# One weight matrix loaded early into two idle buffers, and the last weight groups threaded between the first transposes

## The chip, the cores and the metric

The kernel runs on one Trainium2 chip, on all 8 of its cores. The cores run the same program, each on its own 4096 x 1024 sequence, and exchange nothing. The metric is the device time of the slowest core in microseconds (us); lower is better.

## The reference

One transformer layer in preln form: a Fourier-domain linear attention, and then a mixture of experts. Both parts read a layer norm of their input and add to it.

```python
q = x @ Wq.T; k = x @ Wk.T; v = x @ Wv.T          # x normalised, D = 1024
mem = cumsum(fft(k) * fft(v), over the sequence)
x = x + ifft(mem * conj(fft(q))).real
...
xf = layernorm(x)
shared = silu(xf @ sw_gate) * (xf @ sw_up) @ sw_down
w = top-2 of softmax(xf @ gate_w), normalised, over 8 experts
y = x + shared + sum_e w[e] * (silu(xf @ ew_gate[e]) * (xf @ ew_up[e]) @ ew_down[e])
```

## The kernel before

A core works through its sequence in 8 chunks of 512 tokens. For each chunk it runs attention and then 9 experts, the shared one first. The attention of the next chunk is cut into 108 fragments (`attn_fragments`), which are put between the matmul groups of the experts; that of the first chunk has no experts to hide behind and runs before them.

Ahead of all this the kernel folds the Fourier transform into the weights. For each of Wq, Wk and Wv it multiplies the transposed weight with the real and with the imaginary part of the transform (`c_re`, which lies in the buffer HU at that time, and `c_im`, in PROD). That makes 16 groups for each weight (`m_group`: 2 halves, 8 column blocks `dm`). A group is a chain of 8 matmuls of 128x512 on TensorE (line 218), and then one copy on ScalarE from the PSUM bank to the matrix M (line 346). Three banks (PC, PD, PE2, shown as PE) are used in turn.

A weight goes through the slots 5 and 6 of SLOTS, a ring of 7 slots of 1 MB (bf16) which later holds the expert weights. There is room there for one of the three. `w_dma(0)` loads Wq. `prefetch_until(5)` loads the first five pieces of the shared expert's weights (swg, swu, the first half of swd) into the slots 0 to 4. `w_dma(1)` loads Wk once all groups on Wq have read the slots, and `w_dma(2)` loads Wv once those on Wk have.

All these loads convert fp32 to bf16 on the way, and are issued by GpSimd (POOL) in the order of the program. An instruction that waits on POOL holds up all behind it. The sync engine (SP) issues the other DMAs, also in order: the constants, 8 tiles of x, and then one store for each weight piece (`wsc<-SLOTS`), which saves the converted piece to HBM for the later chunks and waits for that piece's landing.

Semaphores matter for the change. `key_to_sem` gives a POOL DMA that writes no slot the semaphore `d_gw`. `emit` makes every DMA wait until the DMA before it on the same semaphore has landed.

Of the first chunk's fragments, those numbered 0 to 13 are the layer norm of four token tiles in two pairs: statistics (VectorE), Ln and Exp (ScalarE, lines 238 and 241), the normalised tile (VectorE, line 252), and a transposition of each tile by 8 matmuls (TensorE, line 261) with 8 copies into XLNTA (ScalarE, line 268). Fragments 14 and 15 are empty. Fragment 16 is `spec_chainA(0)`, three chains on XLNTA with matrices of Wk and Wq; fragment 17 is `spec_chainB(0)`, the first to use those of Wv. The program before runs the fragments 0 to 16, then all 16 groups on Wv (`wv_groups`), then the rest. XLNTA and XLNTB (1 MB each) are not used before the first transposition; XLNTB is first written by the second layer norm of the chunk.

Of the kernel before, what the change touches and what calls it, by code (L numbers as in the profile page):

```python
# [15 lines left out]
D = 1024  # L16
S = 4096
NBIN = 512
# [42 lines left out]
def _build():  # L61
# [4 lines left out]
    w_dr = [nc.dram_tensor(nm, [D, D], F32, kind="ExternalInput")  # L66
            for nm in ("wq", "wk", "wv")]
# [17 lines left out]
    XLNTA = sbuf("XLNTA", [128, 8 * TC], BF16)  # L85
    XLNTB = sbuf("XLNTB", [128, 8 * TC], BF16)
# [3 lines left out]
    PROD = sbuf("PROD", [128, 8 * TC], BF16)  # L90
# [6 lines left out]
    HU = sbuf("HU", [128, 8 * TC], BF16)  # L97
    SSB = sbuf("SSB", [128, TC], BF16)
    SLOTS = sbuf("SLOTS", [128, NSLOT * 4096], BF16)
# [38 lines left out]
    def key_to_sem(eng, wkeys):  # L138
        for k in wkeys:
            if k.startswith("slot"):  # L140
                return ("dsl" if eng == "gpsimd" else "hsl") + k[4:]
        if eng == "gpsimd":
            return "d_gw"
        for k in wkeys:
            if k.startswith("X"):
                return f"d_x{int(k[1:]) % 4}"
            if k.startswith("ydone"):
                return f"d_y{int(k[5:]) % 2}"
        for k in wkeys:
            if k.startswith("scr"):  # L150
                return "d_s"
            if k in ("ident", "zerot", "a_inv", "b_inv", "xlnta", "xlntb"):
                return "d_c"
        return "d_w"
# [6 lines left out]
    def emit(eng, fn, reads=(), writes=(), inc=False, extra_waits=(), dma_sem=None):  # L161
        idx = len(ops[eng])
        waits = list(extra_waits)

        def need_edge(tok):
            return tok[0] != eng or eng != "tensor"

        for k in reads:
            e = res.get(k)
            if e and e["w"] is not None and need_edge(e["w"]):  # L170
                waits.append(e["w"])
        for k in writes:
            e = res.get(k)
            if e:
                if e["w"] is not None and need_edge(e["w"]):
                    waits.append(e["w"])
                for t in e["r"]:
                    if need_edge(t):
                        waits.append(t)
        if dma_sem is not None:  # L180
            if dma_ordinal[dma_sem] > 0:
                waits.append(("dma", dma_sem, 16 * dma_ordinal[dma_sem]))
            dma_ordinal[dma_sem] += 1
            ops[eng].append([fn, waits, 16, dma_sem, 16 * dma_ordinal[dma_sem]])
        else:
            ops[eng].append([fn, waits, 1 if inc else 0, None, 0])
        tok = (eng, idx)
        for k in reads:
            if k in const_keys:
                continue  # L190
            res.setdefault(k, {"w": None, "r": []})["r"].append(tok)
        for k in writes:
            res[k] = {"w": tok, "r": []}
        return tok

    def dma(eng, out_ap, in_ap, reads=(), writes=(), extra_waits=()):
        return emit(eng, lambda e, o=out_ap, i=in_ap: e.dma_start(out=o, in_=i),
                    reads=reads, writes=writes, extra_waits=extra_waits,
                    dma_sem=key_to_sem(eng, writes))
# [11 lines left out]
    def chain512(bank_ap, bank_key, parts, reads=None, extra_waits=()):  # L211
        n = len(parts)
        for k, pt in enumerate(parts):
            l_, r_ = pt[0], pt[1]
            rk = pt[2] if len(pt) > 2 else reads
            emit("tensor",
                 lambda e, o=bank_ap, l=l_, r=r_, st=(k == 0), sp=(k == n - 1):
                 e.matmul(o, l, r, start=st, stop=sp),  # L218
                 reads=rk, writes=(bank_key,) if k == 0 else (),
                 inc=(k == n - 1),  # L220
                 extra_waits=extra_waits if k == 0 else ())
# [58 lines left out]
    for nm in ("ident", "zerot", "a_inv", "b_inv"):  # L280
        dst = {"ident": IDENT, "zerot": ZEROT,
               "a_inv": AINV, "b_inv": BINV}[nm]
        dma("sync", dst[:, :], cst_d[nm][:, :], writes=(nm,))
    dma("sync", HU[:, :], cst_d["c_re"][:, :],
        writes=tuple(f"hu{k}" for k in range(8)))
    dma("sync", PROD[:, :], cst_d["c_im"][:, :],
        writes=tuple(f"prod{k}" for k in range(8)))
# [14 lines left out]
    def gran_src_fp32(eg, kind):  # L302
        e = eg % NEXP
        half, which = kind % 2, kind // 2
        if e == 0:
            t = sw_dr[which]
            apx = t[half * 512:(half + 1) * 512, :]
        else:
            t = ew_dr[which]
            apx = t[e - 1, half * 512:(half + 1) * 512, :]  # L310
        return apx.rearrange("(k p) f -> p k f", p=128)
# [3 lines left out]
    def prefetch_until(gmax):  # L315
        while gran_next[0] < min(gmax, total_gran):
            g = gran_next[0]
            sl = g % NSLOT
            gk = g % (NEXP * 6)
            slot_view = SLOTS[:, sl * 4096:(sl + 1) * 4096]  # L320
            if g < NEXP * 6:
                dma("gpsimd", slot_view.rearrange("p (k f) -> p k f", f=D),
                    gran_src_fp32(g // 6, g % 6), writes=(f"slot{sl}",))
                dma("sync", wsc_d[gk, :, :], slot_view,
                    reads=(f"slot{sl}",), writes=(f"scr{gk}",))
            else:
                dma("sync", slot_view, wsc_d[gk, :, :],
                    reads=(f"scr{gk}",), writes=(f"slot{sl}",))
            gran_next[0] += 1
# [1 line left out]
    CH_BANKS = [(PC[:, :], "pc"), (PD[:, :], "pd"), (PE2[:, :], "pe")]  # L331
    mb_state = [0]

    def m_group(wi, half, dm):
        def f():
            msb = M_sb[wi * 2 + half]
            bank_ap, bank_key = CH_BANKS[mb_state[0] % 3]
            mb_state[0] += 1
            parts = [(SLOTS[:, 5 * 4096 + k * D + dm * 128: 5 * 4096 + k * D + (dm + 1) * 128],
                      (HU if half == 0 else PROD)[:, k * NBIN:(k + 1) * NBIN],  # L340
                      ("slot5", "slot6", (f"hu{k}" if half == 0 else f"prod{k}")))
                     for k in range(8)]
            chain512(bank_ap, bank_key, parts)
            emit("scalar",
                 lambda e, o=msb[:, dm * NBIN:(dm + 1) * NBIN], i=bank_ap:
                 e.copy(out=o, in_=i),
                 reads=(bank_key,), writes=(f"m{wi * 2 + half}_",), inc=True)
        return f

    def w_dma(wi):  # L350
        dst = SLOTS[:, 5 * 4096: 7 * 4096].rearrange("p (k d) -> p k d", d=D)
        src = w_dr[wi][:, :].rearrange("(k p) d -> p k d", p=128)
        dma("gpsimd", dst, src, writes=("slot5", "slot6"))

    wv_groups = []
    if PLVL >= 2:
        w_dma(0)
        prefetch_until(5)
        for half in range(2):
            for dm in range(8):  # L360
                m_group(0, half, dm)()
        w_dma(1)
        for half in range(2):
            for dm in range(8):
                m_group(1, half, dm)()
        w_dma(2)
        wv_groups = [m_group(2, half, dm) for half in range(2) for dm in range(8)]
    for i in range(6):
        const_keys.add(f"m{i}_")

# [238 lines left out]

    if PLVL >= 3:  # L610
        fr = attn_fragments(0)
        for u in fr[0:16]:
            if u:
                u()
        fr[16]()
        for g in wv_groups:
            g()
        for u in fr[17:]:
            if u:
                u()  # L620
    else:
        for g in wv_groups:
            g()

    expert_global = 0
    for c in range(NCH):
# [15 lines left out]
        for e_i in range(NEXP):  # L642
# [3 lines left out]
            for fm in range(8):  # L646
# [5 lines left out]
                for which, bank_ap, bkey, skA, skB in (  # L652
                        (0, hbank, hkey, s_gA, s_gB),
                        (1, ubank, ukey, s_uA, s_uB)):
                    parts = []
# [18 lines left out]
            for tl in range(NTT):  # L674
                acc = PA if tl % 2 == 0 else PB
                akeys = ("pa0", "pa1") if tl % 2 == 0 else ("pb0", "pb1")
                for dh in range(2):
                    parts = []
# [26 lines left out]
        while frag_i[0] < len(frags):  # L705
            u = frags[frag_i[0]]
# [10 lines left out]
    for eng in ("tensor", "vector", "scalar", "gpsimd"):  # L717
        cnt = 0
        p = []
# [83 lines left out]
```

How the kernel before makes its waits and increments, by code:

```python
            def _go(eng):  # L749
                last = {}
                for fn, waits, inc_n, dsem, _dcnt in ops[eng_name]:
                    for t in waits:
                        snm, val = resolve(t)
                        if val > last.get(snm, 0):
                            eng.wait_ge(sem_handles[snm], val)
                            last[snm] = val
                    instr = fn(eng)
                    if dsem is not None:
                        instr.then_inc(sem_handles[dsem], 16)
                    elif inc_n:
                        instr.then_inc(sem_handles[eng_sems[eng_name]], inc_n)
```

## Time and profile before

| | us |
|---|---|
| median of 3 runs | 3895.39 |
| lowest | 3894.96 |
| the profiled execution, its time | 3894.18 |
| the span of its slowest core (core 1) | 3892.6 |
| the spans of its 8 cores | 3861.0 to 3892.6 |

The profiled execution is 1.2 us below the median, and its span 1.6 us below its own time. The times in the rows below count from the first instruction of core 1. All rows are of that core.

### The profile page before, as it was taken

The page shows a single profiled execution, that of the slowest core. Times are in us where ns is not written, and L with a number is a line of the kernel's source. Part 1 is how long each engine was busy: PE and PEld are TensorE (multiplying, and loading weights), DVE is VectorE, ACT ScalarE, POOL GpSimd, SP SyncE. Part 2 cuts the span into 40 slices and gives each one's busy share as a digit, 9 for nine tenths or more (in the row PEclk, how much of TensorE's full clock was granted, in tenths as well). Part 3 has the DMA queues.
Part 4 walks back from the last instruction along what each step waited for, and adds up shares of the span by engine and source line. Part 5 has one row for each costly group of instructions (what it writes and reads, how often), then busy time and mean ns, then how long its engine had stood idle before and what let it go on. Part 6 is the DMA issues. An engine that isn't in the chain of part 4 may idle for free.

```text
span 3892.6 us, 48529 instructions; the slowest of 8 cores (3861.0 to 3892.6 us)
## 1 busy us (share of the span) xinstructions
PE 3598.6 (92%) x17024; PEld 1630.4 (42%) x17024; DVE 1177.2 (30%) x1784; ACT 725.8 (19%) x1472; POOL 401.6 (10%) x374
## 2 busy tenths in 40 slices
PE   3778797889999999999999999999999999999999
PEld 1333342344444444444444444444444444444444
DVE  0063232232332323332333323333233322322222
ACT  1222110122111311122111311122111311121110
POOL 0000000002300032002300032001210032000000
PEclk8789898999999999999999999999999999999999
DMA  9227989982333433343333433344233432333342
GB/s 212 50 44 145 195 187 203 198 252 90 127 130 139 165 130 130 130 173 130 130 130 130 173 130 129 131 147 157 109 130 150 175 119 119 130 152 152 130 162 109
DMA packets 105196, 556.96 MB, mean 143 GB/s; under 512 B 10112, under 2 KB 10240, under 8 KB 49152
## 3 DMA queue, kind: packets, MB, share of 16 engines
q1 hardware_dynamic: 72288, 490.93, 32.9%
q0 software_dynamic: 32672, 62.93, 11.4%
q8 instruction: 142, 2.33, 0.2%
q14 instruction: 94, 0.77, 0.1%
HBM read 543.36 MB, written 73.40 MB: 158 GB/s over the span
## 4 chain that ended last, share of the span: by engine, by line
PE 86%; DMA 8%; DVE 3%; issue 2%; ACT 1%; DVEq 0%; POOL 0%; ACTq 0%; POOLq 0%; SPq 0%
PE PB L218 36%; PE PA L218 36%; DMA SLOTS<-ewu 6%; PE PD L218 5%; PE PC L218 5%; PE PE L218 4%; DVE X L693 1%; DMA SLOTS<-wk 1%; PE PTR L261 1%; DMA HU<-c_re 0%; DVE X L273 0%; DMA AINV<-a_inv 0%; ACT L572 0%; ACT XLNTB L268 0%; ACT XLNTA L268 0%
## 5 line engine op out<-in xcount | busy, mean ns | idle before, releaser
L218 PE MATMUL PA<-XLNTB,SLOTS 128*128 128x512 bf16 x4608 | 1057.8, 382 | 169.8 <-DMA SLOTS<-ewu 84.7
L218 PE MATMUL PB<-XLNTB,SLOTS 128*128 128x512 bf16 x4608 | 1052.6, 382 | 0.2 <-ACT SSB L667 0.2
L218 PEld LDWEIGHTS PA<-XLNTB,SLOTS 128*128 128x128 bf16 x4608 | 446.1, 98 | 733.6 <-issue 218.2
L218 PEld LDWEIGHTS PB<-XLNTB,SLOTS 128*128 128x128 bf16 x4608 | 453.1, 99 | 551.3 <-issue 20.2
L218 PE MATMUL PB<-SLOTS,HU 128*128 128x512 bf16 x2304 | 520.8, 379 | 0.0
L218 PE MATMUL PA<-SLOTS,HU 128*128 128x512 bf16 x2304 | 520.8, 379 | 0.0
L273 DVE TENSOR_TENSOR HU<-SSB,PA 128x512 bf16<-128x512 bf16 x288 | 198.1, 688 | 1017.5 <-PE PA L218 950.8
L273 DVE TENSOR_TENSOR HU<-SSB,PB 128x512 bf16<-128x512 bf16 x288 | 198.2, 688 | 802.9 <-PE PB L218 767.9
L667 ACT ACTIVATE SSB<-PA 128x512 bf16<-128x512 f32 x288 | 172.3, 598 | 1230.5 <-PE PA L218 1211.7
L218 PEld LDWEIGHTS PB<-SLOTS,HU 128*128 128x128 bf16 x2304 | 224.9, 98 | 268.5
L218 PEld LDWEIGHTS PA<-SLOTS,HU 128*128 128x128 bf16 x2304 | 224.9, 98 | 268.5 <-issue 0.4
L667 ACT ACTIVATE SSB<-PB 128x512 bf16<-128x512 f32 x288 | 172.3, 598 | 811.8 <-PE PB L218 759.7
L693 DVE SCALAR_TENSOR_TENSOR X<-PB,WMUL,X 128x1024 f32<-128x1024 f32 x128 | 164.3, 1283 | 297.9 <-PE PB L218 297.6
L693 DVE SCALAR_TENSOR_TENSOR X<-PA,WMUL,X 128x1024 f32<-128x1024 f32 x128 | 164.3, 1283 | 282.1 <-PE PA L218 282.1
L277 POOL TENSOR_TENSOR TMP<-KRE,VRE 128x512 bf16<-128x512 bf16 x24 | 27.6, 1152 | 1903.1 <-ACT VRE L422 1903.1
L218 PE MATMUL PC<-XLNTA,M 128*128 128x512 bf16 x512 | 124.4, 387 | 3.0 <-ACT XLNTA L268 3.0
L218 PE MATMUL PD<-XLNTA,M 128*128 128x512 bf16 x512 | 122.6, 383 | 0.0
L218 PE MATMUL PE<-XLNTA,M 128*128 128x512 bf16 x512 | 120.9, 379 | 1.1 <-ACT QRE L409 1.1
L277 POOL TENSOR_TENSOR PROD<-TMP 128x512 bf16<-128x512 bf16 x96 | 110.7, 1153 | 18.5 <-POOL TMP L277 9.1
L667 ACT ACT_TABLE_LOAD x36 | 46.2, 1283 | 217.6 <-PE PA L218 215.3
L268 ACT COPY XLNTA<-PTR 128x128 bf16<-128x128 bf16 x256 | 68.4, 267 | 62.9 <-PE PTR L261 43.2
L252 DVE TENSOR_SCALAR XLN<-X,NEGM,RSTD 128x1024 bf16<-128x1024 f32 x64 | 51.3, 807 | 93.3 <-ACT RSTD L241 93.3
(101 smaller groups left out, 1600.1 us busy)
## 6 DMA issues: line engine op xcount, KB each, us to landing
SLOTS<-wsc SPq DMA_DIRECT2D x378, 1024.0 KB, 7.1
wsc<-SLOTS SPq DMA_DIRECT2D x54, 1024.0 KB, 10.3
X<-x SPq DMA_DIRECT2D x32, 512.0 KB, 4.8
SLOTS<-ewg POOLq DMA_DIRECT2D x16, 1024.0 KB, 18.5
SLOTS<-ewu POOLq DMA_DIRECT2D x16, 1024.0 KB, 27.4
SLOTS<-ewd POOLq DMA_DIRECT2D x16, 1024.0 KB, 37.0
y<-X SPq DMA_DIRECT2D x32, 512.0 KB, 5.7
SLOTS<-wq POOLq DMA_DIRECT2D x1, 2048.0 KB, 22.9
```

The source lines that it names most:

```text
L218: e.matmul(o, l, r, start=st, stop=sp),
L252: e.tensor_scalar(o, i, s1, s2, OP.add, OP.mult),
L261: e.transpose(o, i, idn),
L268: e.copy(out=o, in_=i),
L273: lambda e, oo=o, aa=a, bb=b, op_=alu: e.tensor_tensor(oo, aa, bb, op_),
L277: emit("gpsimd", lambda e, oo=o, aa=a, bb=b, op_=alu: e.tensor_tensor(oo, aa, bb, op_), reads=reads, writes=writes, inc=inc)
L667: e.activation(o, i, AF.Silu),
L693: e.scalar_tensor_tensor(o, i0, s, i1, OP.mult, OP.add),
```

## The change

Wk no longer goes through the slots 5 and 6. It is loaded in two halves, the first 512 rows into XLNTA and the last 512 into XLNTB, by two POOL DMAs that stand right behind the load of Wq. A group takes a function that says where its 8 weight blocks lie. `w_dma(1)` is gone, and `w_dma(2)` (Wv) waits for the groups on Wq alone. The 16 groups on Wv now stand in four lots of four behind each of the four transpositions, and all of them ahead of fragment 16.

```diff
-    def m_group(wi, half, dm):
+    def m_lhs_xlnt(k, dm):
+        src = XLNTA if k < 4 else XLNTB
+        kk = k % 4
+        return (src[:, kk * D + dm * 128: kk * D + (dm + 1) * 128],
+                ("xlnta",) if k < 4 else ("xlntb",))
+
+    def m_group(wi, half, dm, lhs_fn):
...
         w_dma(0)
+        for hh, dst in ((0, XLNTA), (1, XLNTB)):
+            dma("gpsimd", dst[:, :].rearrange("p (k d) -> p k d", d=D),
+                w_dr[1][hh * 512:(hh + 1) * 512, :].rearrange("(k p) d -> p k d", p=128),
+                writes=("xlnta" if hh == 0 else "xlntb",))
         prefetch_until(5)
         for half in range(2):
             for dm in range(8):
-                m_group(0, half, dm)()
-        w_dma(1)
+                m_group(0, half, dm, m_lhs_slots)()
         for half in range(2):
             for dm in range(8):
-                m_group(1, half, dm)()
+                m_group(1, half, dm, m_lhs_xlnt)()
         w_dma(2)
...
-        for u in fr[0:16]:
-            if u:
-                u()
-        fr[16]()
-        for g in wv_groups:
+        for i in (0, 1, 2, 3, 4):
+            fr[i]()
+        fr[5]()
+        for g in wv_groups[0:4]:
             g()
-        for u in fr[17:]:
+        fr[6]()
+        for g in wv_groups[4:8]:
+            g()
+        for i in (7, 8, 9, 10, 11):
+            fr[i]()
+        fr[12]()
+        for g in wv_groups[8:12]:
+            g()
+        fr[13]()
+        for g in wv_groups[12:16]:
+            g()
+        for u in fr[16:]:
```

On POOL, at the start of the program, the queue of loads changes like this (GW is the router's weight; `d_gw`, `dsl5` and `spe` are semaphores: of GW's load, of slot 5 and of TensorE).

```order
 L197 DMA GW<-gw 128x8x8
 L197 DMA SLOTS<-wq 128x8x1024
+L197 DMA XLNTA<-wk 128x4x1024 [waits d_gw]
+L197 DMA XLNTB<-wk 128x4x1024 [waits d_gw]
 L197 DMA SLOTS<-swg 128x4x1024 x2
 L197 DMA SLOTS<-swu 128x4x1024 x2
 L197 DMA SLOTS<-swd 128x4x1024
-L197 DMA SLOTS<-wk 128x8x1024 [waits dsl5,spe]
 L197 DMA SLOTS<-wv 128x8x1024 [waits dsl5,spe]
```

The two halves of Wk moved ahead of the five pieces of the shared expert; the second half waits on `d_gw`, on which the first half lands. The load of Wv still stands behind the five pieces.

On TensorE before, from the last group on Wk to the first on Wv (PTR is the bank of the transpositions, XLN the normalised tiles).

```order
L218 MATMUL PD<-PROD,SLOTS 128x512 x8
L261 MATMUL PTR<-IDENT,XLN 128x128 x32
L218 MATMUL PC<-XLNTA,M 128x512 x8
L218 MATMUL PD<-XLNTA,M 128x512 x8
L218 MATMUL PE<-XLNTA,M 128x512 x8
L218 MATMUL PE<-HU,SLOTS 128x512 x8
```

And on TensorE now, from the same place to the third transposition.

```order
L218 MATMUL PD<-PROD,XLNTB 128x512 x4
L261 MATMUL PTR<-IDENT,XLN 128x128 x8
L218 MATMUL PE<-HU,SLOTS 128x512 x8
L218 MATMUL PC<-HU,SLOTS 128x512 x8
L218 MATMUL PD<-HU,SLOTS 128x512 x8
L218 MATMUL PE<-HU,SLOTS 128x512 x8
L261 MATMUL PTR<-IDENT,XLN 128x128 x8
L218 MATMUL PC<-HU,SLOTS 128x512 x8
L218 MATMUL PD<-HU,SLOTS 128x512 x8
L218 MATMUL PE<-HU,SLOTS 128x512 x8
L218 MATMUL PC<-HU,SLOTS 128x512 x8
L261 MATMUL PTR<-IDENT,XLN 128x128 x8
```

The four transpositions stood in a row; now only the first stands ahead of the groups on Wv, and each of the others has four of these groups ahead of it. The three chains on XLNTA moved behind all of them.

On ScalarE now, around the second pair's Ln and Exp (before, they followed the copies of the second transposition at once).

```order
L268 COPY XLNTA<-PTR 128x128 [waits sact] x7
L358 CAST M<-PC 128x512 [waits spe]
L358 CAST M<-PD 128x512 [waits spe,sact]
L358 CAST M<-PE 128x512 [waits spe,sact]
L358 CAST M<-PC 128x512 [waits spe,sact]
L238 ACTIVATE LNV<-LNV 128x2 [waits sdve]
L241 ACTIVATE RSTD<-LNV 128x2 [waits sact]
```

The copies of the fifth to eighth group on Wv now stand ahead of the Ln.

## Rows read from the trace of the kernel before

**Rows 1.** The page's part 1: busy time of the engines.
```profile
PE 3598.6 (92%) x17024; PEld 1630.4 (42%) x17024; DVE 1177.2 (30%) x1784; ACT 725.8 (19%) x1472; POOL 401.6 (10%) x374
```

**Rows 2.** Waits of TensorE, whole span: us in total, times, longest.
```profile
PE PA L218 <- DMA SLOTS<-ewu: 84.7, 15, 9.8
...
PE PD L218 <- DMA SLOTS<-wk: 44.6, 1, 44.6
```

**Rows 3.** Timeline of TensorE: start us, us, what, [idle before <- releaser].
```profile
61.24 1.89 PE L218 MATMUL PC<-PROD,SLOTS 128*128 128x512 bf16 x8
107.73 3.57 PE L218 MATMUL PD<-HU,SLOTS 128*128 128x512 bf16 x8 [44.60 <-DMA SLOTS<-wk]
...
136.38 1.89 PE L218 MATMUL PD<-PROD,SLOTS 128*128 128x512 bf16 x8
140.58 0.99 PE L261 MATMUL PTR<-IDENT,XLN 128*128 128x128 bf16 x8 [2.31 <-DVE XLN L252]
...
150.82 1.01 PE L261 MATMUL PTR<-IDENT,XLN 128*128 128x128 bf16 x8 [5.27 <-DVE XLN L252]
...
167.80 1.89 PE L218 MATMUL PE<-HU,SLOTS 128*128 128x512 bf16 x8 [0.82 <-ACT QRE L409]
...
195.43 1.89 PE L218 MATMUL PC<-XLNTA,M 128*128 128x512 bf16 x8
...
301.86 0.61 PE L261 MATMUL PTR<-IDENT,XLN 128*128 128x128 bf16 x8
302.31 3.62 PE L218 MATMUL PA<-XLNTB,SLOTS 128*128 128x512 bf16 x16
```

**Rows 4.** Timeline of POOL, its DMA issues up to 197 us.
```profile
2.64 0.88 POOL L197 DMA_DIRECT2D SLOTS<-wq  x1
3.51 1.51 POOL L197 DMA_DIRECT2D SLOTS<-swg  x2
...
6.46 0.79 POOL L197 DMA_DIRECT2D SLOTS<-swd  x1
63.67 0.89 POOL L197 DMA_DIRECT2D SLOTS<-wk  x1 [56.43 <-PE PC L218]
138.81 0.88 POOL L197 DMA_DIRECT2D SLOTS<-wv  x1 [74.25 <-PE PD L218]
196.13 0.75 POOL L197 DMA_DIRECT2D SLOTS<-swd  x1 [56.45 <-PE PE L218]
196.88 0.75 POOL L197 DMA_DIRECT2D SLOTS<-ewg  x1
```

**Rows 5.** DMA issues one by one: size, us from issue to landing.
```profile
SLOTS<-wq POOLq DMA_DIRECT2D x1, 2048.0 KB, 22.9
...
SLOTS<-swg POOLq DMA_DIRECT2D x1, 1024.0 KB, 33.1
...
SLOTS<-swg POOLq DMA_DIRECT2D x1, 1024.0 KB, 45.8
...
SLOTS<-swd POOLq DMA_DIRECT2D x1, 1024.0 KB, 80.5
...
wsc<-SLOTS SPq DMA_DIRECT2D x1, 1024.0 KB, 17.9
...
SLOTS<-wk POOLq DMA_DIRECT2D x1, 2048.0 KB, 43.8
...
SLOTS<-wv POOLq DMA_DIRECT2D x1, 2048.0 KB, 17.8
...
SLOTS<-swd POOLq DMA_DIRECT2D x1, 1024.0 KB, 11.6
...
SLOTS<-ewg POOLq DMA_DIRECT2D x1, 1024.0 KB, 19.1
```

**Rows 6.** Two stretches: us, busy of each engine, PEclk, DMA share, GB/s.
```profile
113.40:138.80 25.40, 24.87 (x116) 11.04 (x113) 0.00 (x0) 8.60 (x15) 0.00 (x0) 1.00 0.00 1
...
220.80:308.60 87.80, 63.91 (x326) 29.65 (x324) 46.04 (x109) 26.14 (x71) 0.00 (x0) 0.84 0.00 1
```

More of the change, by code:

```diff
@@ L332, in _build, with m_lhs_slots @@
     mb_state = [0]
-    def m_group(wi, half, dm):
+    def m_lhs_slots(k, dm):
+        return (SLOTS[:, 5 * 4096 + k * D + dm * 128: 5 * 4096 + k * D + (dm + 1) * 128],
+                ("slot5", "slot6"))
+    def m_lhs_xlnt(k, dm):
[4 more added lines that the diff above has]
+    def m_group(wi, half, dm, lhs_fn):
         def f():
@@ L338, in f @@
             mb_state[0] += 1
[L339 to L342, printed above, removed]
+            parts = []
+            for k in range(8):
+                lap, lk = lhs_fn(k, dm)
+                parts.append(((lap),
+                              (HU if half == 0 else PROD)[:, k * NBIN:(k + 1) * NBIN],
+                              lk + ((f"hu{k}" if half == 0 else f"prod{k}"),)))
             chain512(bank_ap, bank_key, parts)
@@ L360, in _build @@
             for dm in range(8):
-                m_group(0, half, dm)()
-        w_dma(1)
+                m_group(0, half, dm, m_lhs_slots)()
         for half in range(2):
             for dm in range(8):
-                m_group(1, half, dm)()
+                m_group(1, half, dm, m_lhs_xlnt)()
         w_dma(2)
-        wv_groups = [m_group(2, half, dm) for half in range(2) for dm in range(8)]
+        wv_groups = [m_group(2, half, dm, m_lhs_slots)
+                     for half in range(2) for dm in range(8)]
     for i in range(6):
```

## Prediction

> **What bounds the kernel now.** I read the page's busy times first: TensorE is busy 92% of the span, the next engine 30% [rows 1]. So only time in which TensorE stands still, or runs at the slow clock, can be won. The list of its waits gives two large ones: 84.7 us in 15 pieces for the experts' weights of the first chunk, and one single wait of 44.6 us for Wk [rows 2]. The change aims at the second. TensorE's timeline shows that place: the last group on Wq ends at 61.24 + 1.89 = 63.1 us, the first on Wk starts at 107.73, the last on Wk ends at 136.38 + 1.89 = 138.3, then come the transpositions and three chains, the groups on Wv run from 167.80 to 195.43, and there the first chain starts that needs their result [rows 3]. I take that start, 195.43 us, as the point to compare: from there on the instructions are the same in both programs.
>
> Then I read what the DMA queue does at that time, since Wk is a DMA. POOL issues Wq at 2.64 us, the five pieces of the shared expert from 3.51 to 6.46, and Wk only at 63.67, when TensorE has read Wq [rows 4]. With the times from issue to landing [rows 5], Wq lands at 2.64 + 22.9 = 25.5 us, the first swg at 36.6, the second at about 4.27 + 45.8 = 50.1, swd at 6.46 + 80.5 = 87.0, and Wk at 63.67 + 43.8 = 107.5. So POOL's loads land one after the other in the order of issue, 12.6 us apart on the mean of the four from swg to swd ((87.0 - 36.6) / 4), and Wk lands 20.5 us behind swd. Alone, the 2 MB of Wv take 17.8 us, 8.9 per MB. Wk was late because it stood behind five pieces of the experts, which come far behind 195 us, and not because it is large.
>
> **The change part by part.** All sums are on core 1 of the profiled execution.
>
> *Wk.* Its first half joins the queue behind Wq, where the first swg stood, with the same size and the same traffic beside it, so it lands at 36.6 us. Its wait on `d_gw` costs nothing, since GW is a transfer of 16 KB issued ahead of Wq. The second half is issued only when the first has landed, and behind a drained queue. What such a fresh start costs follows from two loads at 196 us: swd, issued at 196.13 to an empty queue, lands at 207.7, and the ewg behind it at 196.88 + 19.1 = 216.0. That is 11.6 against 8.3 us, so 3.3 for the start. The second half then lands at 36.6 + 3.3 + 12.6 = 52.5 us. TensorE wants it at 63.0. So the groups on Wk follow those on Wq without a pause: 16 groups at 27.63 / 16 = 1.73 us (167.80 to 195.43 [rows 3]) end at 63.0 + 27.6 = 90.6. The wait of 44.6 us and a cold start are gone, and if that were all, the gain would be 138.3 - 90.6 = 47.7 us.
>
> *What is late next.* Wv can be issued at about 63.7, as Wk was. But its place on the queue is behind the five pieces, and these now start behind the second half of Wk. The first three go at 12.6 us per MB beside the tiles of x and the first stores: 52.5 + 37.8 = 90.3. For the last two and the 2 MB of Wv I take the pace of Wk, 20.5 / 2 = 10.2 per MB, which ran beside stores: 90.3 + 20.5 = 110.8, and Wv at 131.3. Some of these stores will be over by then, as each waits for its piece; with the last 1 MB at the lone 8.9 and the next somewhat under 10.2 it is about 129 us, the value I take. This is the term with the widest bounds: everything from Wq on at the lone 8.9 gives 25.5 + 8.9 + 3.3 + 8 x 8.9 = 108.9; everything from the second half on at the widest spacing seen, 50.1 - 36.6 = 13.5, gives 36.6 + 3.3 + 8 x 13.5 = 147.9. The middle of the two is 128.4.
>
> The Trainium skill, page "DMA: Bandwidth & Descriptors", section "Anatomy of one DMA — SWDGE (gpsimd) path", puts such a DMA at about 2.0 us plus its bytes over 436 GB/s; with the fp32 bytes read that would be an estimate of 6.8 us for 1 MB of bf16, and Wv would be there before TensorE wants it. The lone Wv of this trace took 17.8 us [rows 5] where this estimate gives 11.6 for both its megabytes, and the trace decides.
>
> *TensorE from there.* The first transposition follows the groups on Wk after some 2.3 us, as at 140.58 [rows 3], and ends well before 100 us. Then TensorE waits for Wv and starts cold at about 129.2, as it did on Wk at 107.73. Sixteen groups with a cold start took 138.3 - 107.73 = 30.5 us there. Three transpositions stand between them now, at 302.31 - 301.86 = 0.45 us each when warm: 1.4 us. The third also waits for its normalised tile, because the Ln on ScalarE stands behind the copy of the eighth group: that is the pause of 2.3 us that the first one had at 140.58; it can be nothing if the copies are quicker, or 5.3 as at 150.82, and I take 2.3 since there too only the copy of a group, Ln, Exp and one normalisation lay between. The ScalarE copies of a transposition run beside the four groups behind it and cost nothing; the cover is 6.9 us of groups on TensorE. Then three chains of 1.73 us, warm: 5.2. Sum: 129.2 + 30.5 + 1.4 + 2.3 + 5.2 = 168.6 us against 195.43. **The gain is 26.8 us.**
>
> *The operand.* Groups on Wk read their 128x128 blocks from XLNTA and XLNTB instead of SLOTS: same shape, same count. I take nothing; the bounds are nothing either way and 0.1 us a group (1.6 us), since no row has a difference by buffer.
>
> *After that.* The two loads into slots 5 and 6 and everything later hang on TensorE's progress and move along. The transfer engines stand still from 220.8 to 308.6 us (share 0.00 [rows 6]) until the first expert releases a slot, so the experts' weights come earlier by the same amount. The five pieces and their stores, now late, are through by about 125 us, long before the experts.
>
> The profiled execution took 3894.18, 1.2 below the median: 3894.2 - 26.8 + 1.2 = 3868.6 us against the median of 3895.4, or 0.7% less.
>
> **The rivals.**
> (a) The queue is quicker than I take it, because less stands beside it on the sync engine's queue: Wv at 108.9. For it: the lone pace of 8.9. Against it: the same bytes have to be moved beside it. Gain 26.8 + 20.1 = 46.9, 3848.5 us.
> (b) It is slower: Wv at 147.9 by the widest spacing. Gain 7.9, 3887.5 us.
> (c) Wv comes before TensorE wants it, as it would by the page's formula. Then 90.6 + 2.3 + 0.6 for the first transposition, 27.6 warm, 1.4, 2.3 and 5.2 give 130.0: gain 65.4, 3830 us. The row of the lone Wv speaks against it.
> (d) The gain is given back in the first chunk's experts, whose weights bound TensorE for 84.7 us. It would need the queue to be busy ahead of them; [rows 6] show it idle. 3895 us.
> (e) Slower than before: POOL is stopped by the `d_gw` wait and the whole queue falls to the slowest pace of the start, the 17.9 us of the first store for 1 MB [rows 5]. Then the second half lands at 57.8, the pieces at 147.3 and Wv at 183.1, 54 us later than forecast: 3923 us. From Wv at 156 on the change loses. No load on POOL's queue ever ran at that pace; the store's 17.9 included waiting behind tiles of x.
>
> **How the numbers follow.** Forecast 0.63 (Wv between 120 and 138), (a) 0.17, (b) 0.12, (c) 0.02, (d) 0.04, (e) 0.02. The likeliest time is 3868.6. The range takes the forecast and the nearer half of (a) and (b), Wv from about 114 to 142: 3853 to 3882. A measurement of this kernel tells about 2%, 78 us, from no change. No case passes that; for what I have not thought of I leave 0.01 on each side, and 0.98 for within 2%.
>
> **What would show it.** Right: no wait on Wk; one wait of TensorE for Wv of some 35 us after the first transposition, ending near 129 us; the pieces of the shared expert landing near 65, 78, 90, 100 and 111; the third transposition some 2 us late; the first chain on Wv's matrices near 169; the rest shifted as a whole. Wrong: Wv landing under 115 or over 142, Wk's second half later than 63, or experts that start earlier and end at the old time.

## The result and the profile after

The changed kernel took 3861.05 us at the median, against the 3895.4 of the table above. The ratio to the kernel before is 0.9914, with a 95% interval of 0.9901 to 0.9927. Of 3895.4 us that is 33.5 us less, 28 to 39. Some executions of either kernel are some per cent slower as a whole; the ratios leave them out. The forecast was 26.8 us less, 3868.6 us; the time lies in the range, and the direction and the size are near. But the text took 2% for the least that a measurement can tell from no change, and so gave 0.98 to "within 2%" and 0.01 to a gain beyond it. The interval is 0.13% to each side: the change is faster clear of noise.

TensorE's waits, longest first (us in total, times, longest), in the changed kernel; its slowest core is again core 1, with a span of 3862.6 us:

```profile
PE PA L218 <- DMA SLOTS<-ewu: 94.5, 15, 11.1
...
PE PC L218 <- DMA HU<-c_re: 31.9, 1, 31.9
PE PE L218 <- DMA SLOTS<-wv: 30.0, 1, 30.0
```

Against [rows 2], the wait of 44.6 us on Wk is gone, and one of 30.0 us on Wv stands in its place. Its place shows in the timeline of TensorE (start us, us, what, [idle before <- releaser]):

```profile
61.29 1.03 PE L218 MATMUL PD<-HU,XLNTA 128*128 128x512 bf16 x4
62.16 1.03 PE L218 MATMUL PD<-HU,XLNTB 128*128 128x512 bf16 x4
...
88.06 1.03 PE L218 MATMUL PD<-PROD,XLNTB 128*128 128x512 bf16 x4
91.39 0.61 PE L261 MATMUL PTR<-IDENT,XLN 128*128 128x128 bf16 x8 [2.30 <-DVE XLN L252]
122.04 3.57 PE L218 MATMUL PE<-HU,SLOTS 128*128 128x512 bf16 x8 [30.04 <-DMA SLOTS<-wv]
...
141.49 1.01 PE L261 MATMUL PTR<-IDENT,XLN 128*128 128x128 bf16 x8 [2.27 <-DVE XLN L252]
142.29 3.10 PE L218 MATMUL PD<-PROD,SLOTS 128*128 128x512 bf16 x8
...
157.76 1.89 PE L218 MATMUL PC<-XLNTA,M 128*128 128x512 bf16 x8
...
162.94 1.89 PE L218 MATMUL PC<-XLNTA,M 128*128 128x512 bf16 x8
```

The groups on Wk end at 88.06 + 1.03 = 89.1 us, where they ended at 138.3 before [rows 3]. The first transposition follows after 2.30 us, then TensorE stands still for 30.04. The last row is the first chain on Wv's matrices: 162.94 us, against 195.43 before, 32.5 us earlier (forecast: 168.6). The end of this core's span is 30.0 us earlier.

The queue of POOL in the changed kernel, first its issues (start us, us), then the times from issue to landing, one load a row:

```profile
6.62 0.75 POOL L197 DMA_DIRECT2D XLNTA<-wk  x1 [3.10 <-DMA GW<-gw]
36.28 0.74 POOL L197 DMA_DIRECT2D XLNTB<-wk  x1 [28.91 <-DMA XLNTA<-wk]
37.01 1.50 POOL L197 DMA_DIRECT2D SLOTS<-swg  x2
...
39.95 0.79 POOL L197 DMA_DIRECT2D SLOTS<-swd  x1
62.00 0.89 POOL L197 DMA_DIRECT2D SLOTS<-wv  x1 [21.27 <-PE PC L218]
```

```profile
XLNTA<-wk POOLq DMA_DIRECT2D x1, 1024.0 KB, 29.1
XLNTB<-wk POOLq DMA_DIRECT2D x1, 1024.0 KB, 19.4
SLOTS<-swg POOLq DMA_DIRECT2D x1, 1024.0 KB, 28.0
...
SLOTS<-swd POOLq DMA_DIRECT2D x1, 1024.0 KB, 61.4
SLOTS<-wv POOLq DMA_DIRECT2D x1, 2048.0 KB, 59.8
```

The second half of Wk lands at 36.28 + 19.4 = 55.7 us, the first swg at 65.0, swd at 101.4, and Wv at 62.00 + 59.8 = 121.8 us, 20.4 us behind swd. The same transfer took 17.8 us when it was alone [rows 5]: it was late by its place on the queue, as experiment 3 shows.

### The profile page after: what moved, and what is told of

Same layout as the page of the kernel before. It is cut to its first block, busy times and chain, and to the rows that moved or that the text cites. A ratio compares the mean times of both kernels' runs of the same rounds, so it can differ in the third digit from the quotient of the medians.

```text
span 3862.6 us, 48497 instructions; the slowest of 8 cores (3838.2 to 3862.6 us)
## 1 busy us (share of the span) xinstructions
PE 3586.8 (93%) x17024; PEld 1626.8 (42%) x17024; DVE 1177.5 (30%) x1784; ACT 725.4 (19%) x1472; POOL 402.2 (10%) x375
## 4 chain that ended last, share of the span: by engine, by line
PE 86%; DMA 7%; DVE 3%; issue 1%; another core or an unknown queue 1%; ACT 1%; DVEq 0%; POOL 0%; ACTq 0%; POOLq 0%; SPq 0%
PE PB L218 36%; PE PA L218 36%; DMA SLOTS<-ewu 7%; PE PC L218 5%; PE PD L218 5%; PE PE L218 4%; DVE X L719 1%; PE PTR L261 1%; DMA HU<-c_re 0%; DMA AINV<-a_inv 0%; DVE X L273 0%; ACT L588 0%; ACT XLNTB L268 0%; DVE PSB L600 0%
## 5 line engine op out<-in xcount | busy, mean ns | idle before, releaser
L218 PE MATMUL PA<-XLNTB,SLOTS 128*128 128x512 bf16 x4608 | 1054.5, 381 | 179.7 <-DMA SLOTS<-ewu 94.5
L268 ACT COPY XLNTA<-PTR 128x128 bf16<-128x128 bf16 x256 | 68.4, 267 | 59.8 <-PE PTR L261 39.6
L268 ACT COPY XLNTB<-PTR 128x128 bf16<-128x128 bf16 x256 | 68.4, 267 | 58.2 <-PE PTR L261 38.6
```

## The experiments

The theory after the result: the early load of Wk brings the whole gain, and what is left is the landing of Wv, which is set by the bytes that all queues move ahead of it. The rivals: the threading of the groups carries a part of the gain; the queue has a pace of its own; the experts give the gain back. The first two kernels take the two halves of the change apart. The next two load Wv ahead of the five pieces of the shared expert, with the new order of the groups and with the old.

**1. The early load alone.** The order of fragments and groups is that of the kernel before.

```diff
-        for i in (0, 1, 2, 3, 4):
-            fr[i]()
-        fr[5]()
-        for g in wv_groups[0:4]:
-            g()
...
-        for u in fr[16:]:
+        for u in fr[0:16]:
+            if u:
+                u()
+        fr[16]()
+        for g in wv_groups:
+            g()
+        for u in fr[17:]:
```

Expected: 

> The changed kernel with the first chunk's fragments and the 16 groups on Wv in the order of the kernel before: all four transpositions and the three chains of fragment 16 ahead of the groups. Theory (what is left after the early load of Wk is the landing of Wv at some 122 us, and TensorE may do other work until then): the transpositions and the chains, 20.5 + 9.0 us before, end at 118 instead of 167, TensorE waits 3 to 4 us for Wv, the groups end near 150, and the first chain on Wv's matrices starts near 150 instead of 163: about 12 us less than the changed kernel, 3848 to 3851 us. Rival (threading the groups between the transpositions is a gain in itself): that chain starts at 163 or later and the time is 3861 or more.

The ratio was 0.9900 (0.9878 to 0.9921). TensorE's timeline, on its slowest core:

```profile
110.16 3.57 PE L218 MATMUL PC<-XLNTA,M 128*128 128x512 bf16 x8 [3.02 <-ACT XLNTA L268]
...
115.84 1.89 PE L218 MATMUL PE<-XLNTA,M 128*128 128x512 bf16 x8
126.08 3.57 PE L218 MATMUL PE<-HU,SLOTS 128*128 128x512 bf16 x8 [8.35 <-DMA SLOTS<-wv]
...
156.50 1.89 PE L218 MATMUL PC<-XLNTA,M 128*128 128x512 bf16 x8
```

All four transpositions and the three chains are done by 118 us, while Wv is still on its way. The wait for it is 8.35 us instead of 30.04, although Wv came later here, near 126, and the first chain on Wv's matrices starts at 156.5 instead of 162.9. Over the eight cores that chain starts at 151.1 to 156.5 us here and at 161.9 to 166.5 in the changed kernel. So the early load alone gains no less than the whole change, as far as the ratios tell (the intervals overlap). That it gains 12 us more, as expected, they do not show: 0.9900 against 0.9914 is some 5 us, and the expected time of 3848 to 3851 us came out because the kernel before was faster on this chip too (3889 us). Wv's own landing was 4 us later than expected.

**2. The threading alone.** Wk goes through the slots as before, the groups on Wv stand between the transpositions.

```diff
-        for hh, dst in ((0, XLNTA), (1, XLNTB)):
...
+        w_dma(1)
         for half in range(2):
             for dm in range(8):
-                m_group(1, half, dm, m_lhs_xlnt)()
+                m_group(1, half, dm, m_lhs_slots)()
```

Expected: 

> The kernel before with the new order of the groups on Wv alone; Wk still goes through the slots. Theory (the whole gain is the load of Wk): Wk lands near 107 us as before, Wv near 157; the groups on Wv start with Wv's landing and not at 168, but the second pair's normalisation and the chains now follow behind, so that the first chain on Wv's matrices starts at 196 (before: 195.4): the same as the kernel before within 0.1%, 3893 to 3897 us. Rival (threading carries a part of the gain): 10 us or more below before.

The ratio was 1.0006 (0.9995 to 1.0017): no difference. TensorE, on its slowest core:

```profile
104.37 3.57 PE L218 MATMUL PD<-HU,SLOTS 128*128 128x512 bf16 x8 [41.54 <-DMA SLOTS<-wk]
...
152.77 3.57 PE L218 MATMUL PE<-HU,SLOTS 128*128 128x512 bf16 x8 [14.71 <-DMA SLOTS<-wv]
...
191.63 1.89 PE L218 MATMUL PC<-XLNTA,M 128*128 128x512 bf16 x8
```

From the start of the groups on Wk to the first chain on Wv's matrices it is 191.63 - 104.37 = 87.3 us; before it was 195.43 - 107.73 = 87.7 [rows 3]. (Wk landed 3.3 us earlier in this run.) The threading wins time between the transpositions and pays it again as a wait of 14.7 us on Wv. By itself it is worth nothing here.

**3. Wv ahead of the five pieces**, with the threading as in the change.

```diff
-        prefetch_until(5)
         for half in range(2):
             for dm in range(8):
                 m_group(0, half, dm, m_lhs_slots)()
+        w_dma(2)
+        prefetch_until(5)
...
-        w_dma(2)
```

Expected: 

> The changed kernel with the load of Wv issued ahead of the five pieces of the shared expert (POOL waits there for the groups on Wq, and the pieces are issued behind it at some 62 us). Theory (Wv was late by its place on POOL's queue): Wv lands near 82 us, the wait of 30 us is gone, the first chain on Wv's matrices starts near 129 instead of 163, and the time falls by about 33 us to 3826 to 3832; the pieces land by 130, before the first expert at some 212. Rival 1 (the transfer engines are shared and Wv is late whatever its place): Wv still lands beyond 105 and the gain is under 15 us. Rival 2 (the experts give it back): the chain starts near 129 but the time is 3855 or more.

The ratio was 0.9848 (0.9827 to 0.9870). The issue of Wv, its time to landing and TensorE's timeline, on its slowest core:

```profile
62.92 0.88 POOL L197 DMA_DIRECT2D SLOTS<-wv  x1 [26.24 <-PE PC L218]
63.79 1.50 POOL L197 DMA_DIRECT2D SLOTS<-swg  x2
```

```profile
SLOTS<-wv POOLq DMA_DIRECT2D x1, 2048.0 KB, 18.2
```

```profile
92.30 0.61 PE L261 MATMUL PTR<-IDENT,XLN 128*128 128x128 bf16 x8 [2.30 <-DVE XLN L252]
92.75 1.89 PE L218 MATMUL PE<-HU,SLOTS 128*128 128x512 bf16 x8
...
129.32 1.89 PE L218 MATMUL PC<-XLNTA,M 128*128 128x512 bf16 x8
```

Wv is issued within 1 us of the time of the changed kernel and lands 18.2 us later instead of 59.8. No wait on it is left: the first of its groups follows the first transposition at once. The first chain on Wv's matrices starts at 129.3 instead of 162.9, as expected, and the time follows. Neither rival holds: the engines do bring Wv in time if its place allows, and the experts do not give the gain back.

**4. Wv ahead, but the old order** of fragments and groups: the edits of 1 and of 3 together, in short

```diff
+        w_dma(2)
+        prefetch_until(5)
...
+        for u in fr[0:16]:
...
+        fr[16]()
+        for g in wv_groups:
```

Expected: 

> As e3, with the old order of the groups. Theory: with Wv there in time, threading saves the pauses between the transpositions: here the transpositions end near 109 us, the chains near 118, the groups near 146, and the first chain on Wv's matrices starts near 146, 17 us later than in e3: 3843 to 3849 us. Rival (threading is worth nothing when Wv is there): the same as e3 within 4 us.

The ratio was 0.9898 (0.9880 to 0.9915), and the first chain on Wv's matrices started at 148.3 us on the slowest core:

```profile
120.64 1.89 PE L218 MATMUL PE<-HU,SLOTS 128*128 128x512 bf16 x8 [0.82 <-ACT QRE L425]
148.27 1.89 PE L218 MATMUL PC<-XLNTA,M 128*128 128x512 bf16 x8
```

So with Wv in time, threading is worth 148.3 - 129.3 = 19 us at this point (18 on the mean of the eight cores): it fills the pauses between the transpositions. With Wv late it costs 6 us there on the slowest cores (162.9 against 156.5), since work that needs no Wv stands behind groups that wait for it.

One thing stays open. The chain starts 7 us earlier here than in experiment 1 on the mean of the cores (147.0 against 154.2), and yet the ratios are the same (0.9898 and 0.9900). The waits for the experts' weights are 5 us longer in the mean (80.4 against 75.3), so the experts may have given back a part; intervals of 0.002 to each side, 8 us, cannot decide it.

**5. No drained queue.** The prediction charged 3.3 us for the fresh start of the second half of Wk, which waits for the first half by its semaphore.

```diff
...
+        if eng == "gpsimd" and "xlntb" in wkeys:
+            return "d_gx"
         if eng == "gpsimd":
             return "d_gw"
```

Expected: 

> The changed kernel with a semaphore of its own for the second half of Wk, so that POOL issues it right behind the first half and its queue never drains. Theory (Wv's landing is set by the bytes that all queues have to move ahead of it; while POOL's queue is empty the x tiles move faster): the second half lands near 49 us instead of 55.7, but Wv still lands at 119 to 123 and the time is that of the changed kernel within 3 us. Rival (the fresh start of 3.3 us that the prediction charged is lost for good): Wv lands 3 us or more earlier and the time falls by as much.

The ratio was 0.9919 (0.9889 to 0.9949), that of the changed kernel. On the slowest core:

```profile
7.04 0.75 POOL L199 DMA_DIRECT2D XLNTB<-wk  x1
...
63.51 0.89 POOL L199 DMA_DIRECT2D SLOTS<-wv  x1 [52.02 <-PE PC L220]
```

```profile
SLOTS<-wv POOLq DMA_DIRECT2D x1, 2048.0 KB, 62.9
XLNTA<-wk POOLq DMA_DIRECT2D x1, 1024.0 KB, 32.0
XLNTB<-wk POOLq DMA_DIRECT2D x1, 1024.0 KB, 45.3
```

The second half lands at 7.04 + 45.3 = 52.3 us, and still Wv lands at 63.51 + 62.9 = 126.4. The changed kernel ran beside it on the same chip.

Expected of that: 

> The changed kernel again, to stand beside the next three on the same chip. Wv lands near 122 us on its slowest core and the first chain on Wv's matrices starts near 163; ratio to before 0.990 to 0.993.

No interval can be given for its times. On its slowest core the second half landed at 36.70 + 19.1 = 55.8 us and Wv at 63.70 + 62.7 = 126.4, the same as here. Over the eight cores the second half lands at 49.3 to 54.3 us here and at 52.0 to 58.9 there, and Wv at 123.2 to 126.4 and at 122.6 to 128.4. So the pause of POOL's queue costs Wv's landing nothing: the sync engine's transfers fill the engines meanwhile (a DMA share of 1.02 from 36.7 to 55.8 us there). What I expected of the landing itself, 119 to 123, was drawn from one core of one execution; both kernels were later on this chip.

**6. Fewer bytes ahead of Wv, first try.** The x tiles of the second chunk are loaded behind the stores of the five pieces.

```diff
-    for c0 in (0, 1):
+    for c0 in (0,):
...
         prefetch_until(5)
+        for tl in range(NTT):
+            ap_, k_ = xap(1, tl)
+            dma("sync", ap_, x_tile(1, tl), writes=(k_,))
```

Expected: 

> The changed kernel with the loads of the second chunk's four x tiles (2 MB) moved on the sync engine behind the stores of the five pieces. Theory (bytes): 2.1 MB at some 208 GB/s, about 10 us, no longer stand ahead of Wv, which lands at 110 to 114 us; the first chain on Wv's matrices starts near 153 and the time falls by 8 to 10 us. Rival (the pace of 9 to 10 us per MB is that of POOL's queue, whatever stands beside it): Wv lands at 119 or later and the time stays.

A miss: the ratio was 0.9913 (0.9883 to 0.9943), and Wv landed at 119 us or later, the sign of the rival. On the slowest core swd landed at 43.02 + 57.4 = 100.4 us, 6 us sooner than the 40.35 + 66.2 = 106.6 of the changed kernel on this chip, but Wv at 63.13 + 62.5 = 125.6. The sync engine's timeline shows why, with the tiles' time from issue to landing:

```profile
62.12 45.55 SPq L197 DMA_DIRECT2D wsc<-SLOTS  x5
107.78 2.81 SPq L197 DMA_DIRECT2D X<-x  x4
```

```profile
X<-x SPq DMA_DIRECT2D x4, 512.0 KB, 17.8
```

The tiles were issued from 107.8 us on and took 17.8, right in the time of Wv. The engine issues the last store and goes on; only the stores wait for one another. So the bytes had been moved from ahead of Wv to beside it, and the run does not tell the theory from its rival.

**7. The same, behind Wv.**

```diff
-        w_dma(2)
+        wv_tok = w_dma(2)
+        for tl in range(NTT):
+            ap_, k_ = xap(1, tl)
+            dma("sync", ap_, x_tile(1, tl), writes=(k_,), extra_waits=(wv_tok,))
```

Expected: 

> As e6, but the four x tiles also wait for Wv's landing, so that nothing of them is moved ahead of it or beside it. In e6 the sync engine issued them at about 105 us, right into the time of Wv, and Wv lost what the five pieces had won. Theory (bytes): the pieces land as in e6 (swd near 99 us), and Wv 16 to 20 us behind swd, at 115 to 120 us on most cores, 5 to 9 us sooner than in the changed kernel; the first chain on Wv's matrices starts near 156 to 160 and the time falls by 5 to 9 us, a ratio to before near 0.990. Rival (Wv's landing is not set by the bytes beside it): 123 us or later on most cores.

The ratio was 0.9908 (0.9892 to 0.9924), and the changed kernel's beside it 0.9926 (0.9912 to 0.9939): the intervals overlap, so the times alone do not tell them apart. The trace does. On the slowest core:

```profile
62.94 0.89 POOL L197 DMA_DIRECT2D SLOTS<-wv  x1 [16.66 <-PE PC L218]
```

```profile
SLOTS<-wv POOLq DMA_DIRECT2D x1, 2048.0 KB, 56.5
```

```profile
119.65 3.23 PE L218 MATMUL PE<-HU,SLOTS 128*128 128x512 bf16 x8 [26.72 <-DMA SLOTS<-wv]
```

Wv lands at 119.4 us. In the changed kernel beside it the same core had it at 63.65 + 63.4 = 127.05. Over the eight cores it lands at 116.9 to 121.1 us here and at 124.8 to 127.8 there. So what the sync engine moves ahead of Wv does set its landing, and the rival of experiment 6 falls. 2.1 MB less made it 7.6 us earlier. That is inside the 5 to 9 expected here, but less than the 10 us that 2.1 MB would be at 208 GB/s, which the text of experiment 6 took.

**8. The constants in another order.** Version 3, with the semaphore of 5, and `c_re` and `c_im` loaded first, `a_inv` and `b_inv` behind the x tiles.

```diff
+    dma("sync", HU[:, :], cst_d["c_re"][:, :],
...
-    for nm in ("ident", "zerot", "a_inv", "b_inv"):
+    for nm in ("ident", "zerot"):
...
     for c0 in (0, 1):
...
+    for nm in ("a_inv", "b_inv"):
```

Expected: 

> The kernel with Wv ahead of the five pieces, and two more edits: the second half of Wk has its own semaphore, and the sync engine loads c_re and c_im first and the matrices of the inverse transform last, behind the x tiles. Theory (TensorE's first group waits at 32 us for c_re, which stands behind two matrices used much later): c_re lands before Wq, the first group starts near 27 us, everything follows 4 to 6 us earlier (first chain on Wv's matrices near 124 instead of 129), and the time is 4 to 6 us below that kernel, a ratio to before of 0.982 to 0.985. Rival (Wq then lands later by the same bytes, or Wk's second half comes too late): first group at 31 or later, no gain.

The ratio was 0.9819 (0.9786 to 0.9852). TensorE's first row, on the slowest core:

```profile
28.78 3.57 PE L220 MATMUL PC<-HU,SLOTS 128*128 128x512 bf16 x8 [28.78 <-DMA SLOTS<-wq]
```

The first group starts some 3 us earlier than in 3 and now waits for Wq, not for `c_re`. I had expected 4 to 6 us; Wq lands no sooner (26.4 to 30.5 us over the cores, 25.8 to 30.6 in 3), and so it is now the limit.

**9. Side by side.** The changed kernel, version 3 and version 8, once more on one chip.

Expected of the changed kernel: 

> The changed kernel, beside the next two on one chip: ratio to before 0.990 to 0.993.

Expected of version 3: 

> The kernel with Wv ahead of the five pieces, beside the changed kernel: about 0.009 less than the ratio of the changed kernel, 0.982 to 0.985.

Expected of version 8: 

> The same with the constants in the other order and the second half's own semaphore: TensorE's first group started 2.5 us earlier at the median of the cores in the look before, so a ratio 0.0005 to 0.001 below the one without it, perhaps too little to tell apart. Rival: no difference or slower.

| | ratio to before | interval |
|---|---|---|
| the changed kernel | 0.9926 | 0.9912 to 0.9939 |
| Wv ahead of the pieces (3) | 0.9836 | 0.9820 to 0.9851 |
| constants first too (8) | 0.9824 | 0.9806 to 0.9841 |

Version 3 beats the kernel before and the changed kernel: it is 0.009 of the time before, some 35 us, below the changed kernel, which doubles the gain of the change. Version 8 is not told apart from 3 by these times.

## Why the prediction was right and wrong

**What failed: the resolution.** The step is "A measurement of this kernel tells about 2%, 78 us, from no change. No case passes that", with 0.98 for within 2%. The ratio has an interval of 0.0013 to each side (0.0011 to 0.0033 in the experiments). The forecast's own 26.8 us is 0.7%, five times that, so by its own sum the measurement should have shown a gain, and it showed 0.86% (0.73 to 0.99). No row stands behind the 2%. The table of the kernel before pointed the other way: 3894.2, 3895.0 and 3895.4 us stand in it, within 1.2 us of each other.

**The mis-sized term: Wv's landing.** The sum had 129 us, with "12.6 us per MB beside the tiles of x and the first stores", and 10.2 for the rest. On core 1 it was 121.8, the earliest of all cores in the three executions of the changed kernel (121.8 to 128.4; 126.4 and 127.7 on the slowest cores of the two later ones). So the term was 1 to 7 us too high and inside its bounds, and the error has parts that offset each other, which is luck: on core 1 the second half of Wk landed 3.2 us later than charged, the five pieces took 101.4 - 55.7 = 45.7 us instead of 58.3, and Wv took 20.4 behind swd instead of 18.2. The 12.6 was read where other transfers stood beside the pieces. The rows of the sync engine's queue (packets, MB, share of the 16 engines' time), from the first swg to swd before, and from the second half of Wk to swd after:

```profile
q1 hardware_dynamic: 1584, 7.34, 43.8%
```

```profile
q1 hardware_dynamic: 672, 3.99, 23.8%
```

Beside the pieces that queue moved 7.34 MB before, and 3.99 after.

What holds in place of a spacing is the work of all queues together, with the engines full. From the start to the landing of the last of these transfers (us, busy of each engine, PEclk, DMA share, GB/s), before and after (a share of 1 is busy throughout; as the view counts, it can pass 1 by a little):

```profile
0.00:113.40 113.40, 36.25 (x142) 15.23 (x143) 3.49 (x10) 11.26 (x18) 6.77 (x12) 0.79 0.95 205
```

```profile
0.00:121.80 121.80, 57.78 (x264) 25.88 (x264) 8.31 (x22) 22.52 (x43) 8.25 (x14) 0.88 1.01 208
```

At one rate for all bytes, the 2.1 MB of Wv more would give 113.4 + 2.1 MB / 0.208 MB per us = 123.5, which is near. But that is no rule: in experiment 7 the same rate asks for 10 us and 7.6 came. The queues' rows say why. POOL's converting loads (q0) and the sync engine's plain transfers (q1) before, after, and in experiment 7 (core 3, 0 to 119.4 us):

```profile
q0 software_dynamic: 5760, 9.45, 59.2%
q1 hardware_dynamic: 2736, 13.80, 35.8%
```

```profile
q0 software_dynamic: 6816, 11.55, 67.1%
q1 hardware_dynamic: 2736, 13.80, 33.5%
```

```profile
q0 software_dynamic: 6816, 11.55, 69.0%
q1 hardware_dynamic: 2160, 11.70, 30.0%
```

Share times stretch over MB gives the time that a written MB costs the 16 engines: 7.1 us on q0 in all three, and 2.9 to 3.1 on q1. Experiment 7 moved as many bytes to 119.4 us as the kernel before to 113.4 (23.3 MB), but more of them by converting loads. With the prices of the kernel before, the changed kernel needs 11.55 x 7.1 + 13.80 x 2.94 = 122.6 us of full engines, and the 2.1 MB of tiles in experiment 7 are worth 6.2, against 7.6 measured.

**What held, step by step.**
- Wk's first half landed at 35.7 us (36.6 in the text) and its second at 55.7 (52.5), before TensorE wanted it at 61.3. The groups on Wk followed without a pause and ended at 89.1 (90.6).
- The wait that takes the place of the one removed was named with its place, behind the first transposition, and its size: 35 us forecast, 30.0 measured.
- The third transposition waited 2.27 us for its tile, as charged (2.3). What was not charged: TensorE came back from that pause at the slow clock. The row of that stretch (us, busy of each engine, PEclk, DMA share, GB/s) has a granted clock of 0.64, a mean over time at both levels (0.50 is 1.2 GHz, 1.00 is 2.4), and the first group in it took 3.10 instead of 1.89 us. From the start of the groups on Wv to the three chains it was 157.76 - 122.04 = 35.7 us against 34.2 in the sum.

```profile
141.50:146.00 4.50, 4.50 (x20) 2.26 (x21) 0.57 (x1) 2.65 (x9) 0.00 (x0) 0.64 0.01 4
```

- The operand in another buffer cost nothing: the 32 halves of the groups on Wk start 0.86 us apart (61.29 to 88.06), twice that being the 1.73 of a group from the slots.
- Rival (d), the gain given back by the experts, did not come. The waits for the experts' weights were 94.5 us against 84.7 on core 1, but they differ more than that from core to core (59.5 to 85.3 before, 63.8 to 94.5 after), and their means are 74.5 and 77.7. Version 3 kept its whole gain.

**What the prediction did not ask.** It priced the threading only on the way it was written, and found 1.4 + 2.3 us of costs. It did not ask what TensorE could do during the 35 us that it forecast as a wait. Experiment 1 shows it: three transpositions and three chains that need no Wv stood behind that wait. Its list of two large waits also left out 69.3 us in 42 pieces on VectorE and 32.5 us at the start on `c_re`; the change touches neither, and experiment 8 takes up the second. And it asked of Wk's place on the queue, but not whether Wv could have another, which experiment 3 shows to be worth as much again.

## What to carry to other kernels

When a wait on a DMA is removed, look up what the removed transfer pushes back on its own queue: the next tensor in need may now be the last in line, and moving its issue ahead of loads that nobody wants soon can be worth as much as the change itself. Size such a landing by the time that the transfer engines need for all that the queues bring ahead of it, each kind of transfer at its own price per MB, not by the spacing that neighbours had somewhere else, and let work that does not need the late tensor stand ahead of work that does. State chances against the scatter of the runs in hand, not against a round number.

## What was not expected of the hardware

A written MB did not cost the transfer engines the same on every queue: 7.1 us by a load that converts fp32 to bf16 on POOL's queue, and about 3 us by a plain tile or store on the sync engine's. These prices held in the kernel before, in the changed kernel and in experiment 7; what sets them is not shown.

A queue that drains and starts anew cost its next transfer 4.6 us on the mean of the eight cores (experiment 5: 56.2 against 51.6 us) and the last transfer of the phase nothing, while the transfer engines were busy all the same (share 1.01 from the start to 121.8 us). A transfer that moves behind another on the sync engine's list is not behind it in time: the engine issues and goes on, and the four tiles of experiment 6 ran beside the load that they were meant to leave alone.

And the slow clock after a pause is not the same on every core: after the same pause of 2.26 or 2.27 us before the third transposition, the next group took 3.1 to 3.2 us on 5 of the 24 cores in the three executions of the changed kernel, and 1.89 on the other 19. What decides it is not shown.
